# Expert offsets of a routed feed-forward: two in one register, all unpacked from registers loaded ahead of the first tile

## The chip, the cores and the metric

The kernel runs on one core of a Trainium2 chip. The metric is the device time of one execution in microseconds (us), lower is better. TensorE is called PE below, its weight loads PEld, its sequencer's own instructions PEldq; VectorE is DVE, ScalarE is ACT, GpSimd is POOL, SyncE is SP.

## The reference

A decoder layer over x of 32 sequences x 128 tokens x 128 features, all in float32:

```python
x = x + attention(layernorm(x))            # 16 heads of 64, rotary, causal
x = x + cross(layernorm(x), ctx)           # 16 heads of 8, circular correlation, top 4 lags
x = x + ffn(layernorm(x))

def ffn(x):                                 # x: 4096 tokens x 128
    gates = softmax(x @ router_w)           # 14 routed experts
    top_v, top_i = top_k(gates, 2)
    masked = zeros.at[token, top_i].set(top_v); masked /= masked.sum(-1) + 1e-9
    routed = [silu(rms(x) * rw[n] @ w1[n]) @ w2[n] for n in range(14)]   # hidden size 256
    return einsum(routed, masked) + sum of 2 shared experts of the same shape
```

Only the routed experts bear on this change.

## The kernel before, in words

The layer is one program; the engines run their own instruction streams and meet at semaphores. The first 540 us or so are attention and cross attention. Then the routed part works as follows.

- The 32 sequences are taken as two halves of 16. For each half, `plan(h)` on DVE works out to which row of a buffer in memory each token goes for each of its two experts, so that the rows of one expert stand together and start at a multiple of 128. It also works out which expert each of the `TILES = 45` tiles of 128 rows belongs to, as an offset into the weights (expert number times 256), and writes these 45 numbers into `w_offset` (L1125).
- POOL scatters the tokens with indirect DMAs into `x_rows[half]` (L486), 32 of them for a half, and later, when all tiles of a half are stored in `y_rows[half]`, gathers the results back with 32 more (L503). The gathers of half 0 run in four chunks of eight, under the tiles of half 1. Ahead of a chunk of the first half POOL waits until the chunk before it has landed; DVE adds the gathered rows into `xs` with `combine` (L1194), eight to a turn, in the turns 7, 8 and 9 of the tile loop, and the last chunk behind the loop.
- In between, the tile loop goes over `ALL_TILES = 90` tiles, nine to a turn, in slots that are a software pipeline. Slot n on PE transposes the rows of tile n (L1643) and the hidden values of tile n-3 (L1647), then waits for `tile_copied` >= n (DVE has moved slot n-1's transposes out of PSUM: L1181, L1183, L1186 in that order) and for `tile_activated`, then does three matmuls of tile n-1 with the expert's first matrix (L1658 to L1660) and the second matrix of tile n-4 (L1663, four matmul records a slot). ACT applies SiLU (L740) and moves results out (L747). SP loads three tiles at a time from `x_rows` (L342) and stores three to `y_rows` (L347), three slots after their transposes.
- The column of the weights that a tile reads is known only at run time. PE's sequencer holds it in registers: `reg_load` reads numbers from `w_offset` into a row of registers (L1630, TENSOR_LOAD in the trace), `snap` makes each a value that later instructions may use (L1632, register moves, which the trace shows packed as FUSED_REGOPS), and the matmuls with such a value in their address have register instructions of their own ahead of them (FUSED_REGOPS at L1658 and L1663, ALU_OP at L1659).
- `HELD = 48` offsets are loaded ahead of slot 0, by two loads of 24. The other 42 are loaded between slot 48 and slot 49, by two loads of 21, into registers that are free by then. Both the loads and the moves stand in PE's own stream.

Ahead of the tile loop PE waits for the plan of both halves and for the split of `w1` (L1170 on DVE); behind it come the shared experts of three groups of sequences, and the gathers of half 1 run one after the other until the end.

Of the kernel before, what the change touches and what calls it, by code (L numbers as in the profile page):

```python
# [5 lines left out]
ALU = mybir.AluOpType  # L6
# [5 lines left out]
U32 = mybir.dt.uint32  # L12
# [16 lines left out]
HID = 256  # L29
CH = HID // P  # L30
ROUTED, SHARED = 14, 2
# [8 lines left out]
TILES = (HALF * T * TOP_K + ROUTED * (P - 1)) // P  # L40
# [33 lines left out]
    return slice(i * T, (i + 1) * T) if i < PAIRS else slice(EARLY_AT + (i - PAIRS) * HT, EARLY_AT + (i - PAIRS + 1) * HT)  # L74
ALL_TILES = 2 * TILES
LAG = 4
HALF_GROUPS = HALF // G
EARLY = HALF_GROUPS + 1
CROSS = GROUPS + 3
# [29 lines left out]
def decoder_layer(nc, x, ctx_in, wqT, wkT, wv, woT, bq, bk, bv, bo, xwq, xwk, xwv, xwo,  # L109
                  router, rms_w, w1, w2, consts, out):  # L110
    with ExitStack() as ctx:
        def sb(name, shape, dt=F32):
            return ctx.enter_context(nc.sbuf_tensor(name, shape, dt))
# [6 lines left out]
        def bank(b, n=1, lo=0, hi=None):  # L120
            return banks[:, b * BANK + lo:(b + n - 1) * BANK + (BANK if hi is None else hi)]
# [83 lines left out]
        before_h, ones_h = sb("before_h", [P, P], BF16), sb("ones_h", [P, P], BF16)  # L205
# [9 lines left out]
        var_e, shift3 = sb("var_e", [P, B]), sb("shift3", [P, B])  # L215
        dest_f, dest = sb("dest_f", [P, TOP_K, B]), sb("dest", [P, TOP_K, B], U32)
        tile_e = sb("tile_e", [1, ALL_TILES])
        w_offset = sb("w_offset", [1, LAG + ALL_TILES + LAG], U32)

        x_tile = corr_sb[:, 0:TURN * E].rearrange("p (n e) -> p n e", e=E)  # L220
        y_tile = corr_sb[:, TURN * E:2 * TURN * E].rearrange("p (n e) -> p n e", e=E)
# [544 lines left out]
        def _(dve):  # L766
            steps = [0]

            def then(ins):

                steps[0] += 1
                ins.then_inc(dve_step, 1)
                dve.wait_ge(dve_step, steps[0])
# [39 lines left out]
            first, rest = slice(0, XB), slice(XB, B)  # L813
# [106 lines left out]
            def slot(t):  # L920
                if 0 < t and t + 1 < STEPS:
                    rotate(t + 1, 1, 0)
                    rotate(t + 1, 1, 1)
                if 0 <= t - OP_LAG < B:
                    add_heads(t - OP_LAG)
                if OP_LAG <= t and t + XN_AHEAD < B:
                    split_xnT(t + XN_AHEAD)
                if 0 <= t - 1 < STEPS:
                    invert_sums(t - 1, 2)
                if 0 <= t < OP_LAG:  # L930
                    split_xnT(t + XN_AHEAD)
                if 0 <= t < STEPS:
                    find_max(t, 0)
                    find_max(t, 1)
                if t + AHEAD < STEPS:
                    rotate(t + AHEAD, 0, 0)
                    rotate(t + AHEAD, 0, 1)
                if t < 0:
                    rotate(t + AHEAD, 1, 0)
                    rotate(t + AHEAD, 1, 1)  # L940
                if t == 1 - AHEAD:
                    split_xnT(t + XN_AHEAD)
                    fold_wv()
                if t == REST_AT + 1:
                    dve.wait_ge(std_ready, 2)
                    ln1_scales(rest)
                if 0 <= t < STEPS:
                    find_max(t, 2)
                    invert_sums(t, 0)
                    find_max(t, 3)  # L950
                if t == 0:
                    sequences_stats(slice(XB, 2 * XB))
                if t == REST_AT:
                    sequences_stats(slice(2 * XB, B))
                    variances(rest)
                if t == 0:
                    dve.wait_ge(hi_ready, 3)
                    nc.vector.tensor_tensor(wv_lo, bank(EVEN, 2), wv_hi.bitcast(F32), ALU.subtract).then_inc(lo_ready, 1)
                if t == LN2_AT:
                    variances2(first2)  # L960
                if t == LN2_AT + 2:
                    scales2(first2, 1)
                    nc.vector.tensor_scalar(before_h[:], mask_f, 0.0, None, ALU.is_lt)
                    nc.vector.memset(ones_h[:], 1.0)
                    then(nc.vector.memset(w_offset[:], 0))

            first2, last2 = slice(0, LN2_FIRST), slice(LN2_FIRST, B)
            for t in range(-AHEAD, STEPS + 1):
# [130 lines left out]
            def plan(h):  # L1099

                b = slice(h * HALF, (h + 1) * HALF)

                dve.wait_ge(ranked, 2 * (h + 1))
                then(nc.vector.tensor_scalar(count_n[:], bank(COUNT_BANK)[:, 0:ROUTED], float(P - 1), None, ALU.add))
                then(nc.vector.tensor_scalar(count_m[:], count_n[:], 0xFFFF - (P - 1), None, ALU.bitwise_and))
                then(nc.vector.tensor_tensor(spread_e, count_m[:].unsqueeze(1).broadcast_to([P, ROUTED, ROUTED]),
                                             before_e, ALU.mult))
                then(nc.vector.tensor_reduce(begin[:], spread_e, AX_X, ALU.add))

                then(nc.vector.tensor_tensor(  # L1110
                    place[:, b], bank(ROW_BANKS[h])[:, 0:HALF * ROUTED].rearrange("p (b e) -> p b e", e=ROUTED),
                    begin[:].unsqueeze(1).broadcast_to([P, HALF, ROUTED]), ALU.add))
                for k in range(TOP_K):
                    then(nc.vector.tensor_tensor(picks[k][:, b], picks[k][:, b], place[:, b], ALU.mult))
                    then(nc.vector.tensor_reduce(dest_f[:, k, b], picks[k][:, b], AX_X, ALU.add))
                nc.vector.tensor_copy(dest[:, :, b], dest_f[:, :, b]).then_inc(dest_ready, 1)  # L1116

                then(nc.vector.tensor_tensor(end[:], begin[:], count_m[:], ALU.add))
                behind = past[0:1, 0:TILES * ROUTED].rearrange("p (j e) -> p j e", e=ROUTED)
                tiles = tile_e[:, h * TILES:(h + 1) * TILES]  # L1120
                then(nc.vector.tensor_tensor(behind, end[0:1].unsqueeze(1).broadcast_to([1, TILES, ROUTED]),
                                             tile_start[0:1].unsqueeze(2).broadcast_to([1, TILES, ROUTED]), ALU.is_le))
                then(nc.vector.tensor_reduce(tiles, behind, AX_X, ALU.add))
                then(nc.vector.tensor_scalar(tiles, tiles, float(ROUTED - 1), float(HID), ALU.min, ALU.mult))
                nc.vector.tensor_copy(w_offset[:, LAG + h * TILES:LAG + (h + 1) * TILES], tiles).then_inc(plan_ready, 1)  # L1125

            def add_shared(g, b):
                xg = xs[:, bass.ds(g * G * E, G * E)]
# [99 lines left out]
        def _(pe):  # L1228
# [391 lines left out]
                shared(g, 4 + g % 2)  # L1620

            w2_flat = w2_sb.rearrange("p n c e -> p (n c e)")
            HELD = TILES + LAG - 1
            registers = [pe.alloc_register(f"w_offset_{n}") for n in range(HELD)]
            offsets = {}

            def load_experts(first, count):

                for r in range(0, count, count // 2):
                    pe.reg_load(registers[r:r + count // 2], w_offset[0:1, LAG + first + r:LAG + first + r + count // 2])  # L1630
                for r in range(count):
                    offsets[first + r] = pe.snap(registers[r], min_val=0, max_val=(ROUTED - 1) * HID)  # L1632

            def tile_slot(s):

# [14 lines left out]
                if s.at_least(0):  # L1650

                    pe.wait_ge(tile_copied, s.count(0) if s.has(0) or s.has(1) or s.has(2) or s.has(3) else ALL_TILES + 3)
                    if s.at_least(-3):
                        pe.wait_ge(tile_activated, s.count(-3))
                    if s.has(1):
                        h, r = bank(3 + s.k % 3)[:, 0:HID], (s.k - 1) % 3
                        cols = bass.ds(offsets[s.count(-1)], HID)
                        nc.tensor.matmul(h, x_tile_hi[:, r, :], w1_hi[:, cols], start=True, stop=False)  # L1658
                        nc.tensor.matmul(h, x_tile_hi[:, r, :], w1_lo[:, cols], start=False, stop=False)  # L1659
                        last = nc.tensor.matmul(h, x_tile_lo[:, r, :], w1_hi[:, cols], start=False, stop=True)  # L1660
                    if s.has(LAG):
                        for c in range(CH):
                            last = nc.tensor.matmul(bank(3 + s.k % 3)[:, HID:HID + E],  # L1663
                                                    h_tileT[:, (s.k - LAG) % 3, c * P:(c + 1) * P],
                                                    w2_flat[:, bass.ds(offsets[s.count(-LAG)] + c * E, E)],
                                                    start=(c == 0), stop=(c == CH - 1), skip_group_check=True)
                    last.then_inc(tile_multiplied, 1)

            pe.wait_ge(plan_ready, 2)
            pe.wait_ge(w1_split, 2)  # L1670
            pe.wait_ge(shared_added, EARLY)
            load_experts(0, HELD)
            for n in range(ALL_TILES + LAG):
                if n == HELD + 1:
                    load_experts(HELD, ALL_TILES - HELD)
                tile_slot(Tile(n % TURN, n // TURN))

            pe.wait_ge(tile_copied, ALL_TILES + LAG - 1)
# [69 lines left out]
```

## Time and profile before

| | |
|---|---|
| time, median of 3 runs | 775.82 us (772.82 to 778.12) |
| the profiled execution's own time | 773.01 us |
| its span, first to last instruction | 771.2 us |
| mean granted clock of PE | 0.935 |
| PE busy | 650.8 us (84%), PEld 559.5 us (73%) |
| DVE, ACT, POOL busy | 533.6, 451.7, 436.3 us (69%, 59%, 57%) |
| slots of the tile loop | from 598.2 to about 719.5 us |

The execution that was profiled is at the fast end of the runs: 2.81 us under the median. Busy shares are averages over the whole span; the change touches only the stretch from about 588 us on, so the rows below are of that stretch.

### The profile page before, as it was taken

How to read it: one execution, taken by the hardware profiler on the slowest of the kernel's cores; microseconds unless marked ns; L12 is line 12 of the kernel's file. 1: busy time of each engine (PE TensorE's matmuls, PEld its weight loads, DVE VectorE, ACT ScalarE, POOL GpSimd, SP SyncE). 2: the span in 40 equal slices, each digit the busy share in tenths (PEclk: the TensorE clock that was granted, in tenths of full speed). 3: DMA queues.
4: the chain of work that ended last, by engine and by line, in shares of the span. 5: the costliest groups of instructions: out<-in, count | busy, mean ns of one | idle time of the engine just before them, and what ended most of it. 6: DMA issues, size and time to landing. Idle time of an engine off the chain costs nothing.

```text
span 771.2 us, 25543 instructions
## 1 busy us (share of the span) xinstructions
PE 650.8 (84%) x9669; PEld 559.5 (73%) x9669; DVE 533.6 (69%) x1624; ACT 451.7 (59%) x1665; POOL 436.3 (57%) x401
## 2 busy tenths in 40 slices
PE   2678899999999999999968888956992999699950
PEld 1466788888888888888857766746772899599730
DVE  5969789888888888888862178786732666378222
ACT  3258878778778788778786456655322344244410
POOL 2644868668668668667652145520377770464374
PEclk9979999999999999999998999986797899899985
DMA  9960000000000000000000600000011453354322
GB/s 268 266 205 3 4 3 3 3 3 3 3 3 4 3 3 4 3 3 4 3 3 2 209 11 2 2 0 1 21 52 55 135 163 111 86 156 140 110 78 61
DMA packets 58613, 42.27 MB, mean 55 GB/s; under 512 B 5882, under 2 KB 53762, under 8 KB 58500
## 3 DMA queue, kind: packets, MB, share of 16 engines
q1 hardware_dynamic: 53952, 31.17, 14.0%
q0 software_dynamic: 4096, 8.40, 3.7%
q8 instruction: 80, 1.31, 0.7%
q10 hardware_dynamic: 452, 1.13, 0.4%
q14 instruction: 33, 0.27, 0.1%
HBM read 22.59 MB, written 18.09 MB: 53 GB/s over the span
## 4 chain that ended last, share of the span: by engine, by line
PE 65%; POOL 11%; issue 8%; ACT 6%; DVE 6%; DMA 2%; POOLq 0%; SPq 0%; DVEq 0%; ACTq 0%
PE banks L1302 8%; PE banks L1663 5%; PE banks L1345 5%; POOL x_rows L486 4%; PE banks L1257 4%; PE banks L1317 4%; POOL arena_c L503 4%; PE banks L1360 4%; PE banks L1258 3%; PE banks L1259 3%; PE banks L1647 3%; PE banks L1325 3%; PE banks L1658 2%; PE banks L1368 2%; PE banks L1284 2%
## 5 line engine op out<-in xcount | busy, mean ns | idle before, releaser
L559 ACT ACTIVATE arena_b<-banks,negmax 128x128 f32<-128x128 f32 (+1 forms) x512 | 169.0, 369 | 4.8 <-DVE negmax L886 4.8
L406 POOL TENSOR_TENSOR arena_a<-arena_a 128x1024 f32<-128x1024 f32 x64 | 152.8, 2388 | 29.3 <-DVE arena_a L870 29.3
L412 POOL TENSOR_TENSOR arena_b<-arena_b,rsums 128x384 f32<-128x384 f32 x128 | 103.4, 829 | 101.6 <-DVE rsums L896 101.6
L870 DVE TENSOR_TENSOR arena_a<-banks,tabs 128x1024 f32<-128x1024 f32 x128 | 150.7, 1216 | 2.6 <-PE banks L1259 2.4
L559 ACT ACTIVATION_READ_ACCUMULATOR arena_b<-banks,negmax 128x1 f32 x512 | 120.7, 236 | 0.0
L569 ACT ACTIVATE arena_b<-banks 128x384 f32<-128x384 f32 x128 | 56.9, 500 | 74.8 <-PE banks L1345 74.7
L503 POOL DMA_INDIRECT arena_c<-y_rows,dest x64 | 61.5, 961 | 66.7 <-DMA y_rows<-arena_a 42.3
L486 POOL DMA_INDIRECT x_rows<-arena_c,dest x64 | 65.5, 1023 | 50.8 <-DVE dest L1116 31.6
L740 ACT ACTIVATE arena_a<-banks 128x256 f32<-128x256 f32 x90 | 34.7, 385 | 84.5 <-PE banks L1663 65.3
L1302 PE MATMUL banks<-wo_sb,arena_c 128*128 128x128 f32 x512 | 67.8, 289 | 5.8 <-ACT arena_c L577 2.4
L1302 PEld LDWEIGHTS banks<-wo_sb,arena_c 128*128 128x128 f32 x512 | 63.1, 201 | 10.4 <-issue 7.9
L1257 PE MATMUL banks<-xnT_hi,wqk 128*128 128x512 f32 x128 | 61.4, 479 | 8.4 <-DVE arena_a L870 7.0
L881 DVE TENSOR_TENSOR banks<-banks,mask_h 128x256 f32<-128x256 f32 x128 | 53.9, 421 | 17.3 <-PE banks L1325 17.3
L1345 PE MATMUL banks<-cst,arena_b 128*128 128x128 f32 x384 | 56.2, 281 | 5.8 <-DVE xnT_lo L838 2.9
L1181 DVE CAST x_tile_hi<-banks 128x128 fp32r<-128x128 f32 x90 | 26.3, 292 | 48.0 <-PE banks L1647 36.1
L884 DVE TENSOR_REDUCE negmax<-banks 128x2 f32<-128x256 f32 x128 | 54.4, 425 | 4.4
L1663 PE MATMUL banks<-arena_b,arena_a 128*128 x360 | 55.2, 276 | 0.1
L1345 PEld LDWEIGHTS banks<-cst,arena_b 128*128 128x128 f32 x384 | 43.9, 142 | 14.7 <-DVE xnT_lo L838 3.8
L1258 PE MATMUL banks<-xnT_lo,wqk 128*128 128x512 f32 x128 | 52.3, 409 | 0.0
L1259 PE MATMUL banks<-xnT_hi,wqk 128*128 128x512 f32 x128 | 52.3, 409 | 0.0
L1663 PEld LDWEIGHTS banks<-arena_b,arena_a 128*128 128x128 f32 x360 | 48.0, 192 | 0.3 <-issue 0.3
L1643 PE MATMUL banks<-cst,arena_a 128*128 128x128 f32 x90 | 25.4, 285 | 21.9 <-DMA arena_a<-x_rows 14.4
(203 smaller groups left out, 1613.2 us busy)
## 6 DMA issues: line engine op xcount, KB each, us to landing
x_rows<-zeros SPq DMA_DIRECT2D x2, 2880.0 KB, 17.2
arena_a<-x_rows SPq DMA_DIRECT2D x30, 192.0 KB
y_rows<-arena_a SPq DMA_DIRECT2D x30, 192.0 KB, 2.3
xs<-in_x SPq DMA_DIRECT2D x4, 512.0 KB, 11.9
arena_b<-in_w SPq DMA_DIRECT2D x1, 2048.0 KB, 9.6
out_x<-xs SPq DMA_DIRECT2D x8, 256.0 KB, 2.5
x_rows<-arena_c,dest POOLq DMA_INDIRECT x64, 2.2
arena_c<-y_rows,dest POOLq DMA_INDIRECT x64, 2.5
```

Of the source, the lines that this page charges most:

```text
L406: nc.gpsimd.tensor_tensor(qkT[:, s % 2, a], parts[:, m % 2, 0], parts[:, m % 2, 1], ALU.add).then_inc(rope_done, 1)
L412: nc.gpsimd.tensor_tensor(blocks, blocks, rsums[:, t % 2, a].unsqueeze(2).broadcast_to([P, BLOCKS, HT]), ALU.mult)\
L486: nc.gpsimd.indirect_dma_start(out=x_rows[half], out_offset=bass.IndirectOffsetOnAxis(ap=dest[:, k, b:b + 1], axis=0), in_=xr[:, b * E:(b ...
L503: nc.gpsimd.indirect_dma_start(out=back[:, m * E:(m + 1) * E], out_offset=None, in_=y_rows[half], in_offset=bass.IndirectOffsetOnAxis(ap=d ...
L559: last = nc.scalar.activation(probs[:, t % 2, a, stretch(n)], bank(S_BANK + a)[:, stretch(n)], ACT.Exp, bias=negmax[:, a, n:n + 1], accum_ ...
L870: nc.vector.tensor_tensor(parts[:, m % 2].rearrange("p u h (n t) -> p (u h) n t", t=2 * T)[:, two], raw.unsqueeze(1).broadcast_to([P, 2, G ...
L1257: nc.tensor.matmul(bank(QK_BANK + h), hi, xnT_hi[:, g % 2], start=True, stop=False)
L1258: nc.tensor.matmul(bank(QK_BANK + h), hi, xnT_lo[:, g % 2], start=False, stop=False)
L1259: nc.tensor.matmul(bank(QK_BANK + h), lo, xnT_hi[:, g % 2], start=False, stop=True).then_inc(qk_projected, 1)
L1302: last = nc.tensor.matmul(bank(heads_bank(b))[:, 0:E], headsT[:, g % 2, c, n * T:(n + 1) * T], wo_sb[:, c, :], start=(c == 0), stop=(c == ...
L1345: last = nc.tensor.transpose(bank(EVEN + a % 2)[:, n * P:(n + 1) * P], probs[:, t % 2, a, n * P:(n + 1) * P], ident)
L1663: last = nc.tensor.matmul(bank(3 + s.k % 3)[:, HID:HID + E], h_tileT[:, (s.k - LAG) % 3, c * P:(c + 1) * P], w2_flat[:, bass.ds(offsets[s. ...
```

## The change: what it does

- `w_offset` has 45 entries in place of 98. `plan(0)` writes none; `plan(1)` writes for each n the number offset(n + 45) * 4096 + offset(n) with one `scalar_tensor_tensor`. `plan_ready` is counted to 1.
- PE loads all 45 of these ahead of slot 0, by three loads of 15. No load stands in the loop, and no register moves are made of them.
- In each slot that has a tile, ahead of the matmul at L1658 and behind its two waits, one register operation takes the offset out of the pair: a mask with 4095 for the tiles 0 to 44, a right shift by 12 for the tiles 45 to 89. Its result goes into a register of its own, which `snap(..., donate=True)` takes over.
- The memset of `w_offset` at L965 is gone.

```diff
-        w_offset = sb("w_offset", [1, LAG + ALL_TILES + LAG], U32)
+        w_offset = sb("w_offset", [1, TILES], U32)
...
-                    nc.vector.memset(ones_h[:], 1.0)
-                    then(nc.vector.memset(w_offset[:], 0))
+                    then(nc.vector.memset(ones_h[:], 1.0))
...
-                nc.vector.tensor_copy(w_offset[:, LAG + h * TILES:LAG + (h + 1) * TILES], tiles).then_inc(plan_ready, 1)
+                if h == 1:
+
+                    nc.vector.scalar_tensor_tensor(w_offset[:], tiles, float(PAIR), tile_e[:, 0:TILES], ALU.mult, ALU.add)\
+                        .then_inc(plan_ready, 1)
...
-            HELD = TILES + LAG - 1
-            registers = [pe.alloc_register(f"w_offset_{n}") for n in range(HELD)]
+            pairs = [pe.alloc_register(f"w_offsets_{n}") for n in range(TILES)]
             offsets = {}
 
-            def load_experts(first, count):
-
-                for r in range(0, count, count // 2):
-                    pe.reg_load(registers[r:r + count // 2], w_offset[0:1, LAG + first + r:LAG + first + r + count // 2])
-                for r in range(count):
-                    offsets[first + r] = pe.snap(registers[r], min_val=0, max_val=(ROUTED - 1) * HID)
+            def unpack(n):
+
+                one, both = pe.alloc_register(f"w_offset_{n}"), pairs[n % TILES]
+                if n < TILES:
+                    pe.reg_alu(one, both, PAIR - 1, ALU.bitwise_and)
+                else:
+                    pe.reg_alu(one, both, PAIR.bit_length() - 1, ALU.logical_shift_right)
+                offsets[n] = pe.snap(one, donate=True, min_val=0, max_val=(ROUTED - 1) * HID)
...
                     if s.has(1):
+                        unpack(s.count(-1))
                         h, r = bank(3 + s.k % 3)[:, 0:HID], (s.k - 1) % 3
...
-            pe.wait_ge(plan_ready, 2)
+            pe.wait_ge(plan_ready, 1)
             pe.wait_ge(w1_split, 2)
             pe.wait_ge(shared_added, EARLY)
-            load_experts(0, HELD)
+            for n in range(0, TILES, TILES // 3):
+                pe.reg_load(pairs[n:n + TILES // 3], w_offset[0:1, n:n + TILES // 3])
             for n in range(ALL_TILES + LAG):
-                if n == HELD + 1:
-                    load_experts(HELD, ALL_TILES - HELD)
                 tile_slot(Tile(n % TURN, n // TURN))
```

## Rows read from the trace of the kernel before

**Rows 1.** The chain that ended last, 640 to 680: start us, us, what.

```profile
656.81 0.44 PE banks L1663 x4
657.25 7.53 issue
664.79 0.47 PE banks L1643
...
666.32 0.85 PE banks L1663 x4
...
668.40 0.44 PE banks L1663 x4
...
671.90 0.44 PE banks L1663 x4
```

**Rows 2.** Lines L1630 and L1632, 586 to 594, then 656 to 666: ns min/median/max, starts.

```profile
L1630 PEldq TENSOR_LOAD <-w_offset x2: 1672/1802/1932, 588.4 to 590.4; - x2
L1632 PEldq FUSED_REGOPS  x5: 145/175/187, 592.1 to 593.1; - x5
...
L1630 PEldq TENSOR_LOAD <-w_offset x2: 1644/3513/5382, 656.6 to 658.3; - x2
L1632 PEldq FUSED_REGOPS  x5: 43/175/180, 663.7 to 664.7; - x5
```

**Rows 3.** Three stretches: length, PE, PEld, DVE, ACT, POOL busy, PEclk, DMA share, GB/s.

```profile
645.00:656.80 11.80, 11.80 (x100) 11.23 (x99) 7.93 (x30) 5.53 (x20) 0.00 (x0) 1.00 0.42 120
656.80:664.80 8.00, 0.47 (x6) 0.28 (x4) 0.34 (x2) 0.55 (x2) 3.06 (x4) 0.79 0.24 66
664.80:676.00 11.20, 11.20 (x80) 10.73 (x81) 6.50 (x24) 3.87 (x14) 7.45 (x8) 0.85 0.33 89
```

**Rows 4.** The timeline, PEld and DVE, 653 to 657: start us, us, engine, line.

```profile
653.74 0.19 PEld L1658 LDWEIGHTS banks<-wqk,x_tile_hi 128*128 128x128 f32 x1 [0.18 <-issue]
...
654.88 0.19 PEld L1658 LDWEIGHTS banks<-wqk,x_tile_hi 128*128 128x128 f32 x1
...
655.68 0.14 PEld L1643 LDWEIGHTS banks<-cst,arena_a 128*128 128x128 f32 x1
655.71 0.28 DVE L1186 TENSOR_TENSOR x_tile_lo<-banks,x_tile_hi 128x128 fp32r<-128x128 f32 x1
...
656.13 0.19 PEld L1658 LDWEIGHTS banks<-wqk,x_tile_hi 128*128 128x128 f32 x1
...
656.32 0.29 DVE L1181 CAST x_tile_hi<-banks 128x128 fp32r<-128x128 f32 x1 [0.32 <-PE banks L1647]
...
656.86 0.28 DVE L1186 TENSOR_TENSOR x_tile_lo<-banks,x_tile_hi 128x128 fp32r<-128x128 f32 x1
```

**Rows 5.** Lines L1658 (606 to 656.3) and L1659 (all): PE's register instructions.

```profile
L1658 PEldq FUSED_REGOPS  x42: 42/42/42, 606.6 to 656.0; - x42
...
L1659 PEldq ALU_OP  x90: 32/32/42, 599.5 to 716.1; - x90
```

**Rows 6.** The chain ahead of the first tile, 580 to 600.

```profile
595.53 2.60 DMA arena_a<-x_rows
...
598.17 0.49 PE banks L1643
```

**Rows 7.** The timeline of POOL and DVE in the second half of the loop and behind it.

```profile
660.83 0.98 POOL L503 DMA_INDIRECT arena_c<-y_rows,dest  x1 [25.91 <-DMA y_rows<-arena_a]
...
693.36 0.95 POOL L503 DMA_INDIRECT arena_c<-y_rows,dest  x1 [0.30 <-issue]
696.59 0.95 POOL L503 DMA_INDIRECT arena_c<-y_rows,dest  x1 [2.28 <-DMA arena_c<-y_rows,dest]
...
722.84 0.95 POOL L503 DMA_INDIRECT arena_c<-y_rows,dest  x1 [16.41 <-DMA y_rows<-arena_a]
...
706.33 0.35 DVE L1194 SCALAR_TENSOR_TENSOR xs<-arena_c,best_n,xs  x1
```

**Rows 8.** What writes `w_offset` on DVE.

```profile
L1125 DVE CAST w_offset<-tile_e x2: 174/175/176, 551.4 to 568.2; 1x45 uint32<-1x45 f32 x2
L965 DVE MEMSET w_offset<- x1: 140/140/140, 404.2 to 404.2; 1x98 uint32 x1
```

More of the change, by code:

```diff
@@ L76 @@
 LAG = 4
+PAIR = 4096
+assert ROUTED * HID <= PAIR
 HALF_GROUPS = HALF // G
```

## The prediction

> **What bounds the kernel now.** I went from the whole to the place. The chain that ended last runs, from about 540 us on, through POOL's scatters, then through the tile loop on PE, then through POOL's gathers of half 1 to the end; so every microsecond that the tile loop loses or gains should arrive at the end, if nothing else is late next. In the middle of that loop the chain holds one piece that is no work at all: 7.53 us of "issue", from 657.25 to 664.79, between the last matmul of slot 48 and the first of slot 49 [rows 1]. "Issue" says only that no semaphore released it, so I looked for what PE's sequencer did in that time: the two register loads of L1630, which start at 656.6 and 658.3 and take 1.644 and 5.382 us, and behind them five packed register moves of L1632 from 663.7 to 664.7 [rows 2]. 1.64 + 5.38 + about 1.0 accounts for all of it. The sequencer had put the matmuls of slot 48 into PE's queue before it took up the load (it starts at 656.6, the last four matmuls at 656.81), which is why 8.1 us of sequencer show as 7.53 us of idle PE.
>
> The stretches tell what this drags behind it: PE is busy for 11.80 of 11.80 us ahead of the gap at a granted clock of 1.00, for 0.47 of 8.00 us in it, and behind it the clock of the next 11.2 us is 0.85 [rows 3], the mean of 1.2 GHz at first and 2.4 GHz after. The slots show the price: the second-matrix matmuls start at 656.81 (slot 48), 666.32 (49), 668.40 (50) and 671.90 (53) [rows 1].
>
> Elsewhere the loop has a steady pace. 42 slots between 606.6 and 656.0 give 49.4 / 41 = 1.205 us a slot [rows 5]. What sets that pace matters for the cost side. PE looks fully busy, but each slot's first weight load at L1658 comes a fixed time behind the end of DVE's L1186: 655.71 + 0.28 = 655.99, then 656.13, 0.14 us later [rows 4]. Take the round trip: weight load at L1658 at 654.88, the next slot's transposes at 655.68, DVE's L1181 at 656.32, end of L1186 at 656.86 + 0.28 = 657.14, and 0.13 to 0.14 us to the weight load of the slot after next. That is 2.39 to 2.40 us for two slots, the same as 656.13 - 653.74 = 2.39 [rows 4], and as 2 x 1.205. So two round trips, one over the even and one over the odd slots, set the pace, and not the matmuls alone; the register instruction of 42 ns at L1658 [rows 5] lies inside the 0.14 us, on the path.
>
> **The change, part by part.** All sums are against the profiled execution: 773.01 us, span 771.2, so 1.8 us around the span, which I leave as it is.
>
> *The two loads and 42 moves in mid loop go.* From slot 48 to slot 53 the second-matrix matmuls take 671.90 - 656.81 = 15.09 us; five slots at 1.205 are 6.03. The difference, 9.06, say 9.1 us, is the whole price: about 7.7 of idle and 1.4 of slots at the lower clock. Gain 9.1 us. In it is the one load of 5.382 us beside three of 1.644 to 1.932 [rows 2]; were it an accident of this execution, 5.38 - 1.67 = 3.7 us of the gain would not be there in others, leaving 5.4. I take it as regular, because this execution of 773.01 us is near the fastest of the three runs (772.82) and none lies 3.7 us below it.
>
> *Three loads of 15 in place of two of 24 ahead of slot 0.* The first load starts at 588.4 and the moves end near 593.25 [rows 2]; the first tile's rows land at 598.13, and PE starts at 598.17 [rows 6]. Loads of 24 and 21 registers cost nearly the same (1.67 and 1.64), so three of 15 are about 3 x 1.65 = 5.0 us, at most 3 x 1.93 = 5.8, until 593.4 to 594.2; the 48 moves (about 1.1 us) go. The cover is the scatter and load of the first tile, with 4 us to spare. Cost 0. Without that cover it would be the excess over 9.7 us (588.4 to 598.17).
>
> Rule against row: at 24 registers in 1.67 us the trace has 70 ns a register, and a fixed part on top can't be told from it. The Trainium skill, "Runtime: NRT & Kernel Launch", section on instruction fetch mechanics, puts a register load at about 200 ns a register even in bulk. By the page the 45 registers would be an estimate of 9.0 us, which still ends under the first tile, and the 42 of mid loop 8.4 us against 7.03 measured; the trace does not agree for three of its four loads, and the rows stand.
>
> *One register operation per tile.* It stands behind the two waits of a slot and ahead of the matmul at L1658, so it lies on both round trips. It is not in the trace; the bounds are these. Packed with the two operations that are there: ten moves take about 175 ns, the last packet of two takes 43 [rows 2], so 132 / 8 = 17 ns more each. By itself: an ALU_OP is 32 ns [rows 5], and the step from one packet to the next (592.1 to 593.1 in four steps, 250 ns for 175 ns of work) leaves some 60 to 75 ns between [rows 2], so up to 105 ns. Below zero it can't come, as nothing is taken from that place. I take 17, because the moves of different `snap` calls were packed together when they stood side by side, and this operation stands next to the address operations of L1658. A delay of d on a round trip of two slots is d/2 a slot: 90 x 17 / 2 = 0.8 us; the other end 90 x 105 / 2 = 4.7 us.
>
> *DVE.* The cast in `plan(0)` (0.17 us) and a memset (0.14 us) go; in `plan(1)` a `scalar_tensor_tensor` on 45 elements stands for a cast of 0.175 us [rows 8]. They are issued behind the `dest` that POOL waits for, and both plans (551.4, 568.2) are 20 us and more ahead of the first load at 588.4. No wait becomes later: `plan_ready` at 1 is reached by the same instruction as 2 was. 0 us.
>
> *What is late next.* DVE's combine of chunk 2 in slot 81 needs gathers that don't move: the first issue at 660.83 waits for a store of slot 48, ahead of the stall. The last gather of chunk 2 is issued at 693.36 and has landed at about 696.55, as the next issue at 696.59 shows; the combine comes at 706.33 [rows 7]. Slack 9.7 us, against a shift of 8.3. Chunks 0 and 1 have more, chunk 3 is combined behind the loop. Just enough: 0 us, and it caps what can be gained at 9.7. Behind the loop POOL waits for the last store (722.84, 16.41 us idle before it) and then issues 32 gathers back to back; all of this moves with the loop.
>
> Sum: -9.1 + 0.8 = -8.3. The profiled execution would be 764.7 us. The median of the runs is 775.82, 2.8 above it; taken from that, 767.5 us, which I forecast.
>
> **The rivals.**
>
> *The long load was an accident.* For: three loads of the same kind are 1.64 to 1.93. Against: no run is 3.7 us under the profiled one, and the long one began as a store and a load of tiles were issued, as in every execution. Gain 5.4, cost 0.8: 771.2.
>
> *The register operation stands alone* and costs up to 105 ns with its step. For: at L1659 a single one does stand alone. Against: there it has no neighbour. Cost up to 4.7: 771.4.
>
> *The loads show at the front.* If a load up there takes the rate of the long one, 5382 / 21 = 256 ns a register, 45 take 11.5 us, until 599.9, 1.8 us behind 598.17: net -6.5, 769.3. Against: both loads up there were quick, with POOL's scatters in flight as they will be.
>
> *DVE's wait for the gathers takes over.* If chunks come later because tile traffic lies over them from the first (they had PE's pause for themselves until 664.8), each 1 us past the margin of 1.4 costs 1 us. I price 3 us of delay: 1.6 lost, 769.1.
>
> *The unpacking costs more than the stall: slower.* If the sequencer, to write a register that a queued matmul's address came from, must let PE's queue run dry, each slot loses the run-ahead. The price from which it decides is 9.1 us / 45 = 202 ns a slot on the round trips. A drained queue would lay bare what PE now has in hand. The shorter of two neighbouring slots, 654.88 - 653.74 = 1.14 us [rows 4], bounds PE's own work from above; with a weight load of 0.14 and the 0.14 from release to weight load bared on top [rows 4] a slot is 1.42, 90 x 0.215 = 19 more, less 9.1: about 786. Against: register instructions at L1658 stand in each slot already and the pace is that of the DVE round trip.
>
> *It doesn't do what it says:* the registers don't hold 45 values and some loads come back into the loop. 776.
>
> **How the numbers follow.** Forecast 0.59; accident 0.15; operation alone 0.10; loads at the front 0.04; gathers 0.06; slower 0.04; nothing 0.02. The lower end is the profiled execution less the full 9.1 (763.9), a little under: 763.5. The upper end takes in the accident and the lone operation at 771.2 and 771.4 with little more, 772.0. Outside stay slower, nothing, both bad halves together and the tail of the run-to-run spread (772.82 to 778.12): about 2 in 10. 1%, about what can be told from no change, is 7.76 us, or 768.1: the forecast lies just beyond it. Of its 0.59 I give 0.43 to beyond, and 0.04 of the others: faster 0.47, within 1% 0.49, slower 0.04.
>
> **What would show it.** No TENSOR_LOAD behind 594, and no "issue" piece of microseconds in the loop's chain; granted clock 1.00 from 604 to the loop's end; three loads between 588.4 and 594.2; the register instruction at L1658 at 59 ns in place of 42, and a pace of 1.205 + 0.009 = 1.214 us a slot; the weight load behind L1186 by 0.15 to 0.16; POOL's first gather still at about 660.8 and the combine of chunk 2 about 698, 1.4 us behind its landing; the first gather of half 1 at about 714.5. It is wrong if the pace is over 1.25, if DVE waits for gathers in slot 81, or if other executions of before prove to lack the long load.

## The result, and the profile after

| | changed kernel | before |
|---|---|---|
| median | 767.37 us (764.81 to 769.45, 8 runs) | 773.04 us (769.95 to 778.12, 8 runs) |
| ratio of the runs | 0.9924, 95% interval 0.9895 to 0.9953 | |
| the profiled execution | 766.10 us, span 764.3 | 773.01 us, span 771.2 |
| mean granted clock of PE | 0.944 | 0.935 |

The change makes the kernel faster by 0.76%, 5.7 us between the medians. In a later set of runs on another chip the same code gave 767.27 us against 771.18, ratio 0.9949 (0.9933 to 0.9966), 3.9 us. So the gain is some 4 to 6 us, where 8.3 were forecast. The forecast of 767.5 us lies on the measured 767.37 only because it was taken from the three runs known then, with a median of 775.82; eight runs of before have 773.04. That the time came out is luck: an error in the base and one in the gain cancel.

The chain that ended last holds no long "issue" piece in the loop any more; where before had 7.53 us between slot 48 and slot 49 [rows 1], slots follow each other. It holds a new piece instead, 5.00 us of a tile load, with PE standing for some of it. The chain of the changed kernel, 658 to 670 (start us, us, what):

```profile
659.26 0.45 PE banks L1669 x4
...
660.52 0.46 PE banks L1669 x4
...
662.79 5.00 DMA arena_a<-x_rows
667.79 0.14 issue
667.92 0.30 PE banks L1648
```

The busy times by stretch answer to [rows 3]: the granted clock is 1.00 where it was 0.79 and 0.85 (columns: PE, PEld, DVE, ACT, POOL busy, PEclk, DMA share, GB/s).

```profile
644.00:657.50 13.50, 13.50 (x111) 12.67 (x111) 9.01 (x33) 5.96 (x23) 0.00 (x0) 1.00 0.41 118
657.50:664.80 7.30, 7.30 (x62) 6.95 (x60) 4.92 (x18) 3.35 (x13) 3.02 (x4) 1.00 0.43 109
664.80:676.00 11.20, 10.34 (x85) 9.74 (x85) 6.75 (x25) 4.78 (x18) 6.36 (x7) 1.00 0.55 141
```

The sequencer's own instructions, by line, answer to [rows 2] and [rows 5]. All loads are ahead of the loop, but two of the three take 3.84 and 3.89 us for 15 registers, longer than the 1.67 and 1.93 us of before for 24. The first takes 1.91. The mask of the tiles 0 to 44 (L1634) is an instruction of its own; the shift of the tiles 45 to 89 (L1636) is packed with the address operations into one of 69 to 75 ns, where two alone take 42 (L1664, first half).

```profile
L1679 PEldq TENSOR_LOAD <-w_offset x3: 1910/3838/3890, 585.9 to 591.8; - x3
L1634 PEldq ALU_OP  x45: 36/36/42, 596.9 to 652.4; - x45
L1636 PEldq FUSED_REGOPS  x45: 69/73/75, 653.7 to 708.9; - x45
L1664 PEldq FUSED_REGOPS  x45: 37/42/42, 597.0 to 652.5; - x45
```

The timeline shows what this does to the step from the end of DVE's L1190 to the weight load at L1664, which was 0.13 to 0.14 us [rows 4]: 645.85 + 0.28 to 646.36 is 0.23 us in the first half, 673.85 + 0.28 to 674.29 is 0.16 us in the second. The pace went up by more than was forecast: 41 weight loads at L1664 from 604.5 to 655.1 are 50.6 / 40 = 1.265 us a slot with the mask, and 27 from 669.5 to 701.1 are 31.6 / 26 = 1.215 with the shift (before: 1.205). The prediction said 1.214 and named a pace over 1.25 as a sign that it is wrong; in the first half that sign is there.

```profile
645.85 0.28 DVE L1190 TENSOR_TENSOR x_tile_lo<-banks,x_tile_hi 128x128 fp32r<-128x128 f32 x1
646.36 0.19 PEld L1664 LDWEIGHTS banks<-wqk,x_tile_hi 128*128 128x128 f32 x1
...
673.85 0.28 DVE L1190 TENSOR_TENSOR x_tile_lo<-banks,x_tile_hi 128x128 fp32r<-128x128 f32 x1
674.29 0.19 PEld L1664 LDWEIGHTS banks<-wqk,x_tile_hi 128*128 128x128 f32 x1
```

```profile
L1664 PEld LDWEIGHTS banks<-wqk,x_tile_hi x41: 186/186/187, 604.5 to 655.1; 128*128 128x128 f32 x41
L1664 PEld LDWEIGHTS banks<-wqk,x_tile_hi x27: 186/186/188, 669.5 to 701.1; 128*128 128x128 f32 x27
```

At both ends of the loop, the chain (first three rows) and the timeline of POOL and DVE (the others) answer to [rows 6, 7]. The last load ends at 591.8 + 3.89 = 595.7, the first tile has landed at 593.01 + 2.49 = 595.50, and PE starts behind both. The gathers begin at 660.86, as before. Chunk 2 has landed when the next gather is issued, 697.80, which is 1.2 us later than the 696.59 of before; its combine is at 698.50, so 0.7 us of the margin were left.

```profile
593.01 2.49 DMA arena_a<-x_rows
595.50 0.23 issue
595.74 0.46 PE banks L1648
```

```profile
660.86 0.98 POOL L505 DMA_INDIRECT arena_c<-y_rows,dest  x1 [28.43 <-DMA y_rows<-arena_a]
...
697.80 0.95 POOL L505 DMA_INDIRECT arena_c<-y_rows,dest  x1 [1.84 <-DMA arena_c<-y_rows,dest]
...
715.87 0.95 POOL L505 DMA_INDIRECT arena_c<-y_rows,dest  x1 [8.32 <-DMA y_rows<-arena_a]
...
698.50 0.35 DVE L1198 SCALAR_TENSOR_TENSOR xs<-arena_c,best_n,xs  x1
```

The two profiled executions differ by 6.9 us of span, and not all of that is the change. From the first to the last weight load of the expert matmuls before took 599.5 to 716.0, 116.5 us; after takes 597.1 to 709.0, 111.9 us: 4.6 us come from the loop. The other 2.4 us were there when the loop began (595.74 against 598.17 [rows 6]). The granted clock differs in two stretches long before it. In before:

```profile
404.00:412.00 8.00, 7.69 (x162) 7.29 (x162) 1.83 (x9) 3.02 (x13) 1.61 (x2) 0.79 0.01 2
505.00:515.00 10.00, 5.89 (x25) 4.70 (x24) 7.25 (x43) 4.36 (x9) 1.06 (x1) 0.66 0.00 0
```

and in the changed kernel:

```profile
404.00:412.00 8.00, 7.27 (x168) 6.37 (x168) 3.01 (x14) 4.34 (x19) 1.62 (x2) 1.00 0.01 2
505.00:515.00 10.00, 5.86 (x30) 5.13 (x30) 7.44 (x42) 6.13 (x13) 1.06 (x1) 0.83 0.00 0
```

This is chance, and not the missing memset. The changed kernel itself, profiled again in e10 below, has 0.79 and 0.66 in these stretches, as before has here, and its first weight load of the expert matmuls is at 599.0; e2 below, which is before with its memset, has 1.00 and 0.83, and its first is at 597.7. So the length of the loop is the better measure of the change. It was 116.5 us in before, 111.9 in the changed kernel and 110.9 (599.0 to 709.9) in e10: 4.6 and 5.6 us of gain, as the medians say. Runs of one kernel differ by 4 to 8 us, and such differences have to be taken out before two traces are compared.

### The profile page after: what moved, and what is told of

It reads as the page before. It is cut to its first block, busy times and chain, and to the rows that moved or that the text cites. A ratio compares the mean times of both kernels' runs of the same rounds, so it can differ in the third digit from the quotient of the medians.

```text
span 764.3 us, 25576 instructions
## 1 busy us (share of the span) xinstructions
PE 650.2 (85%) x9669; PEld 556.7 (73%) x9669; DVE 533.1 (70%) x1622; ACT 451.8 (59%) x1665; POOL 436.2 (57%) x401
## 3 DMA queue, kind: packets, MB, share of 16 engines
q0 software_dynamic: 4096, 8.40, 3.9%
## 4 chain that ended last, share of the span: by engine, by line
PE 63%; POOL 11%; issue 8%; ACT 7%; DVE 6%; DMA 4%; SPq 0%; POOLq 0%; DVEq 0%; ACTq 0%
PE banks L1306 8%; PE banks L1349 5%; PE banks L1669 4%; POOL x_rows L488 4%; PE banks L1261 4%; PE banks L1321 4%; POOL arena_c L505 4%; PE banks L1364 4%; PE banks L1263 3%; PE banks L1262 3%; PE banks L1329 3%; PE banks L1652 2%; PE banks L1664 2%; DMA arena_a<-x_rows 2%; PE banks L1372 2%
## 5 line engine op out<-in xcount | busy, mean ns | idle before, releaser
L488 POOL DMA_INDIRECT x_rows<-arena_c,dest x64 | 65.4, 1022 | 50.8 <-DVE dest L1117 31.6
L1306 PEld LDWEIGHTS banks<-wo_sb,arena_c 128*128 128x128 f32 x512 | 62.0, 199 | 10.7 <-issue 8.1
L1198 DVE SCALAR_TENSOR_TENSOR xs<-arena_c,best_n,xs 128x128 f32<-128x128 f32 (+1 forms) x64 | 19.3, 347 | 35.7 <-DMA arena_c<-y_rows,dest 35.7
```

What stands on the lines that cost most here:

```text
L488: nc.gpsimd.indirect_dma_start(out=x_rows[half], out_offset=bass.IndirectOffsetOnAxis(ap=dest[:, k, b:b + 1], axis=0), in_=xr[:, b * E:(b ...
L1306: last = nc.tensor.matmul(bank(heads_bank(b))[:, 0:E], headsT[:, g % 2, c, n * T:(n + 1) * T], wo_sb[:, c, :], start=(c == 0), stop=(c == ...
```

## The experiments

Each is timed against before on its own chip; the first four shared one chip and one set of runs of before, the next four another, the last three a third.

**e1: the unpacking taken off the path.** On top of the changed kernel:

```diff
-                        unpack(s.count(-1))          # ahead of the matmul at L1664
...
                     last.then_inc(tile_multiplied, 1)
+                if s.count(0) < ALL_TILES:
+                    unpack(s.count(0))
```

> The changed kernel, but each tile's offset is taken out of its pair at the end of the slot before, behind that slot's matmuls of the second matrix, where PE's sequencer has work queued and waits for nothing. Round-trip theory (a register operation between DVE's last copy and the weight load at L1664 costs half its step in each slot, and costs nothing elsewhere): the weight load comes 0.13 to 0.14 us behind DVE's L1190 again, the pace returns from about 1.24 to 1.205 us a slot in the first half, and the kernel is 2.5 to 3.5 us faster than the changed one. Rival (the lost time lies with tile loads that land late, whatever PE does): the pace without those waits is the same as in the changed kernel, and the time too, within 1 us.

Measured: 763.08 us (761.29 to 766.46), before 772.19, ratio 0.9891 (0.9861 to 0.9922). The same masks and shifts are issued, and the weight load stands where it did in before: 645.77 + 0.28 to 646.18 is 0.13 us. 39 weight loads from 604.0 to 649.7 give 45.7 / 38 = 1.203 us a slot, as before had 1.205. The loop, 596.8 to 704.3, is 107.5 us long.

```profile
645.77 0.28 DVE L1190 TENSOR_TENSOR x_tile_lo<-banks,x_tile_hi 128x128 fp32r<-128x128 f32 x1
646.18 0.19 PEld L1663 LDWEIGHTS banks<-wqk,x_tile_hi 128*128 128x128 f32 x1
...
L1634 PEldq ALU_OP  x45: 36/36/42, 595.5 to 649.0; - x45
L1663 PEld LDWEIGHTS banks<-wqk,x_tile_hi x39: 186/186/190, 604.0 to 649.7; 128*128 128x128 f32 x39
```

What follows: the 9.1 us of the stall arrive, as near as the runs can tell, once nothing is added to the round trip. The medians differ by 772.19 - 763.08 = 9.1, with an interval of 6.0 to 10.7 by the ratio, and the loop is 116.5 - 107.5 = 9.0 us shorter. DVE now waits for chunk 2 of the gathers, for 0.62 us: the rival that the prediction called "DVE's wait for the gathers takes over" begins about here.

```profile
694.80 0.35 DVE L1198 SCALAR_TENSOR_TENSOR xs<-arena_c,best_n,xs  x1 [0.62 <-DMA arena_c<-y_rows,dest]
```

**e2: only the unpacking, on the kernel before.** The loaded numbers are moved as before, and the mask is applied in the slot.

```diff
                     if s.has(1):
+                        pe.reg_alu(masked_off, loaded[s.count(-1)], 4095, ALU.bitwise_and)
+                        offsets[s.count(-1)] = pe.snap(masked_off, donate=True, min_val=0, max_val=(ROUTED - 1) * HID)
```

> The kernel before, with its own loads and the stall in mid loop, plus one mask with 4095 per tile behind the two waits (the values stay the same). Round-trip theory, with a mask that stands alone and a step of 97 ns as in the changed kernel's trace: 90 x 97 / 2 = 4.4 us slower than before, pace 1.253 us a slot. By the price that the prediction took, 17 ns: 0.8 us slower, pace 1.214. Rival (late tile loads): no change.

Measured: 776.66 us (776.05 to 780.35) against 772.19, ratio 1.0070 (1.0044 to 1.0095): 4.5 us slower. 40 packets from 606.2 to 655.0 are 48.8 / 39 = 1.251 us a slot.

```profile
L1658 PEldq ALU_OP  x90: 36/36/42, 597.4 to 718.8; - x90
L1662 PEldq FUSED_REGOPS  x40: 42/42/42, 606.2 to 655.0; - x40
```

What follows: a register operation of 36 ns that stands alone on the round trip costs 4.5 us / 90 = 50 ns a slot, half of the 0.10 us by which it moved the weight load in the changed kernel (0.23 against 0.13). The loop of this execution, 597.7 to 719.0, is 4.8 us longer than that of before. The model of two round trips holds; the price that I put into it did not.

**e3: the stall put back.**

```diff
             for n in range(ALL_TILES + LAG):
+                if n == 49:
+                    for r in (15, 30):
+                        pe.reg_load(pairs[r:r + 15], w_offset[0:1, r:r + 15])
                 tile_slot(Tile(n % TURN, n // TURN))
```

> The changed kernel with two register loads of 15 put back between slot 48 and slot 49 (they read the same pairs again). If loads in mid loop were the cost of before: idle PE of 3 to 9 us there, plus 1 to 1.5 us of slots at the lower clock; 5 to 10 us slower than the changed kernel. If the long load of before was an accident, near the lower end: 1.65 x 2 + 1.4 - 0.5 of run-ahead = 4.2 us. Rival (the stall only gave time to tile loads and gathers, which else wait themselves): under 3 us slower.

Measured: 775.17 us (772.89 to 778.42), ratio 1.0046 (1.0027 to 1.0065) against before, so 8 us above the changed kernel (767.3). The chain has the piece again. The granted clock behind it is 0.50, the lower of the two levels, and slots 49 and 50 take 2.4 and 2.1 us (663.66 to 666.03 to 668.16). The last two rows are busy times by stretch, with the granted clock behind those of the five engines:

```profile
L1683 PEldq TENSOR_LOAD <-w_offset x2: 3563/3722/3882, 656.1 to 660.0; - x2
656.75 6.91 issue
663.66 0.45 PE banks L1648
...
666.03 0.21 PE banks L1648
...
668.16 0.21 PE banks L1648
...
663.60:666.00 2.40, 2.34 (x11) 2.37 (x12) 0.82 (x3) 0.00 (x0) 1.79 (x3) 0.50 0.20 55
666.00:668.10 2.10, 2.10 (x12) 2.10 (x11) 0.82 (x3) 0.55 (x2) 1.49 (x3) 0.50 0.13 33
```

What follows: loads in mid loop are the cost; nothing soaks them up. 30 registers take 7.4 us here where before took 7.0 for 42, so a load's time does not go by its size alone. The starts of the loads set me on a track: those from byte 0, 16, 112 and 208 of `w_offset` were short, those from 60, 120 and 292 long, in each of the traces read so far.

**e4: an unpacking that is packed.**

```diff
-                    pe.reg_alu(one, both, PAIR - 1, ALU.bitwise_and)
+                    pe.reg_alu(one, both, PAIR, ALU.python_mod)
```

> The changed kernel with a remainder by 4096 in place of the mask with 4095 for the tiles 0 to 44. If the mask's cost is that it is not packed with the address operations of L1664, and a remainder is packed as the shift is (one packet of about 70 ns): the weight load comes 0.17 us behind DVE's L1190 in both halves, the pace of the first half drops from 1.24 to about 1.22, and the kernel is 1 to 2 us faster than the changed one. Rival (the operation itself is dear, packed or not): no change.

Measured: 764.55 us (763.93 to 766.18), ratio 0.9905 (0.9879 to 0.9931). In place of a mask and a packet there is one packet, of 81 ns (median), and 645.87 + 0.28 to 646.32 is 0.17 us:

```profile
L1634 PEldq FUSED_REGOPS  x45: 70/81/89, 598.0 to 652.2; - x45
...
645.87 0.28 DVE L1190 TENSOR_TENSOR x_tile_lo<-banks,x_tile_hi 128x128 fp32r<-128x128 f32 x1
646.32 0.19 PEld L1664 LDWEIGHTS banks<-wqk,x_tile_hi 128*128 128x128 f32 x1
```

What follows: whether an operation joins the packet beside it depends on which operation it is. A mask does not, a remainder and a shift do. Expected were 45 x (0.10 - 0.04) / 2 = 1.4 us. The ratio is below those of the two sets of the changed kernel (0.9924 and 0.9949) by 1.5 and 3.4 us; with the first of them the intervals overlap. The loop is 109.3 us long (598.1 to 707.4); less what PE waited for late tile loads (0.4 us here, 1.7 and 0.2 in the two profiles of the changed kernel) it is 1.3 to 1.8 us shorter than theirs.

**e5: the same registers, loaded from aligned places.** The 45 pairs stand in three groups of 15 that start at entry 0, 16 and 32.

```diff
-                pe.reg_load(pairs[n:n + TILES // 3], w_offset[0:1, n:n + TILES // 3])
+                pe.reg_load(pairs[n:n + TILES // 3], w_offset[0:1, n // 15 * 16:n // 15 * 16 + TILES // 3])
```

> The changed kernel; only the place of the 45 pairs in w_offset differs: three groups of 15, each starting at a multiple of 16 entries (64 bytes), so that the loads of 15 registers read from byte 0, 64 and 128 in place of 0, 60 and 120. The registers are the same. Alignment theory (so far loads from byte 0, 16, 112 and 208 took 1.64 to 1.97 us for 15 to 24 registers, those from 60, 120 and 292 took 0.25 us a register): the second and third load drop from 3.84 and 3.89 us to under 1.9 each, and the last load ends about 4 us sooner. The time falls by 0 to 0.5 us only, as the first tile lands just as the loads end. Rival (the registers' own numbers, or what else goes on at that time, make a load long): the loads stay at 3.8.

Measured: 768.38 us (764.62 to 769.06), ratio 0.9931 (0.9907 to 0.9955), no different from the changed kernel's. The loads, in two overlapping windows:

```profile
L1681 PEldq TENSOR_LOAD <-w_offset x2: 1661/1782/1902, 589.6 to 591.6; - x2
L1681 PEldq TENSOR_LOAD <-w_offset x2: 1661/1724/1787, 591.6 to 593.3; - x2
```

What follows: 3.84 and 3.89 us became 1.66 and 1.79 with the same registers, at the same place of the program, under the same scatters. The place in `w_offset` decides. And 4 us less up front bring nothing to the end: the cover that the prediction named, the first tile's scatter and load, is there.

**e6: before, with its long load aligned.** 42 as 20 + 22 in place of 21 + 21.

> The kernel before, with the 42 offsets of mid loop loaded as 20 + 22 in place of 21 + 21, so that the second load reads from byte 288 (a multiple of 16) and not 292. Alignment theory: the second load takes about 1.7 us in place of 5.38, the idle time of PE falls from 7.5 to about 3.9 us, and the kernel is 3.5 to 4 us faster than before. Rival (the long load comes from the DMA traffic that starts there): it stays at 5.4 us, and the time is the same as before.

Measured: 768.68 us (767.48 to 770.40) against 772.57, ratio 0.9942 (0.9920 to 0.9964).

```profile
L1631 PEldq TENSOR_LOAD <-w_offset x2: 1375/1811/2247, 656.8 to 658.2; - x2
657.46 4.12 issue
```

What follows: 7.53 - 4.12 = 3.4 us of before's stall were due to one load that began at byte 292 (5.38 us then, 2.25 now). The DMA traffic that starts there was still there: SP issued a store and a load at 658.05 and 658.80, as at 657.87 and 658.62 in before. The medians differ by 3.9 us, so moving one cut by one entry gives much of what the whole change did.

**e7: tile loads issued ahead of the stores** (SP's order written out, each load about a slot sooner), on the changed kernel.

> The changed kernel, with SP's order turned round and written out: each load of three tiles is issued ahead of the store it stood behind, some 1.2 us sooner. If tile loads that land late cost the changed kernel time (three waits of PE in its trace, about 2 us in all), these waits go and the kernel is 1 to 2.5 us faster than the changed one. Rival (they are chance, one or none in other executions, or the store that is now later is needed): within 1 us.

Measured: 766.35 us (763.90 to 768.90), ratio 0.9920 (0.9894 to 0.9945). Who waited for tile loads between 590 and 722 (total us, times, longest; the longest is the first tile), first in the changed kernel:

```profile
PE banks L1648 <- DMA arena_a<-x_rows: 16.1, 4, 14.4
```

and in this one:

```profile
PE banks L1642 <- DMA arena_a<-x_rows: 14.4, 1, 14.4
```

The three waits, 16.1 - 14.4 = 1.7 us, are gone from this execution, but the time doesn't tell the two kernels apart, so what they cost on average stays open. They come without the unpacking too: e6, which has none, has two late tile loads, 1.4 us, in its trace.

```profile
PE banks L1644 <- DMA arena_a<-x_rows: 15.7, 3, 14.3
```

**e8: both findings together**, e1 and e5.

> The changed kernel with both findings: offsets taken out of their pairs at the end of the slot before, and the pairs placed so that every load starts at a multiple of 64 bytes. Against the kernel with the first alone (763.1 us, 0.989 of before) 0 to 0.5 us better; against before 9 to 9.5 us, ratio about 0.988. Rival (the loads up front were not exposed at all): the same as with the first alone.

Measured: 763.03 us (760.40 to 763.75) against 772.57, ratio 0.9865 (0.9840 to 0.9890). The alignment adds nothing that can be told beside e1's 763.08. This beats both kernels: about 4 us under the changed one, 9.5 under before.

**e9: what a register load costs.** Twelve further loads ahead of slot 0.

> The changed kernel with twelve more register loads behind its three, ahead of slot 0, which read the same pairs into the same registers again. As first entry and count: (0,1) (1,1) (0,4) (1,4) (0,8) (0,12) (0,15) (1,14) (2,13) (3,12) (4,11) (8,7). Theory from the loads so far: one access costs 0.25 to 0.28 us; from a start at a multiple of 16 bytes (entry 0, 4, 8) one access fetches four registers, and what is left over, and every register of a load that starts elsewhere, is an access of its own. So 0.27, 0.26, 0.28, 1.0, 0.55, 0.83, 1.6, 3.6, 3.3, 3.1, 1.3, 1.05 us. Rival (a fixed part of about 1.4 us on an aligned load): 1.4 us and more for each of those at entry 0. The whole starts its tile loop some 15 us later; its time says only that.

The time, 778.85 us in one run, holds these loads. Only eight loads of the fifteen stand in the trace (those whose registers a later load writes whole are not there). Each row below has two of them; L1681 is the new line:

```profile
L1679 PEldq TENSOR_LOAD <-w_offset x2: 3820/3917/4014, 587.1 to 591.2; - x2
L1681 PEldq TENSOR_LOAD <-w_offset x2: 1618/2580/3542, 595.1 to 596.7; - x2
L1681 PEldq TENSOR_LOAD <-w_offset x2: 3067/3132/3196, 600.3 to 603.6; - x2
L1681 PEldq TENSOR_LOAD <-w_offset x2: 1157/1240/1322, 606.7 to 608.1; - x2
```

In order: 15 registers from byte 60 and from 120, 4.01 and 3.82 us; 15 from byte 0, 1.62; 14 from 4, 3.54; 13 from 8, 3.20; 12 from 12, 3.07; 11 from 16, 1.32; 7 from 32, 1.16. What follows: the forecasts 1.6, 3.6, 3.3, 3.1, 1.3 and 1.05 hold within 0.11 us, and a fixed part of 1.4 us is out (seven registers take less than that). Of the short loads at entry 0 and 1 the trace shows nothing.

**e10: the changed kernel again.**

> The changed kernel itself, beside the next one on the same chip. Its median again 5 to 6 us under before (ratio 0.992 to 0.993). The profile shows which parts of the first are chance: if the tile loads that landed late (three in the first profile) are chance, their number differs; the loads up front take 1.9, 3.8 and 3.9 us again, and the masks and shifts put the weight load 0.23 and 0.16 us behind DVE again.

Measured: 767.27 us (766.46 to 769.32) against 771.18. Ratio 0.9949 (0.9933 to 0.9966), 3.9 us and not the 5 to 6 expected; the interval, 2.6 to 5.2 us, just reaches them. One tile load was late, by 0.2 us in all, in place of three:

```profile
PE banks L1648 <- DMA arena_a<-x_rows: 14.6, 2, 14.4
```

**e11: e8 with e7's order.**

> The best so far (offsets taken out at the end of the slot before, pairs aligned) with SP's loads of tiles issued ahead of the stores, written out. If late tile loads take time in some executions of the best: its median falls by up to 1 us and its runs lie closer together. Rival (there are none, as in the profile of the best): the same time, 763 us, ratio about 0.987.

Measured: 763.48 us (761.74 to 765.45), ratio 0.9896 (0.9878 to 0.9914). The rival holds: no better than e8.

## Why the prediction was right or wrong

- **The stall, 9.1 us: right.** e1 brings 9.1 us with it gone (9.0 in the loop of its trace), and e3 gives 8 back with two loads in its place. The granted clock from 644 to 676 is 1.00, as said.
- **The long load is regular: right, for a reason I didn't have.** I argued from the spread of the runs. e2 repeated it in the same place (5.38 us from 658.6), and e6 took 3.4 us of the stall away by a start at a multiple of 16 bytes. That a load of 24 registers costs nearly what one of 21 costs was read as "size hardly matters", and carried over to the three loads of 15. Those took 1.91 + 3.84 + 3.89 = 9.6 us, not about 5.0, because I did not look at where each load starts. That this cost next to nothing is luck: the cover was 9.7 us, and PE started 0.23 us behind the first tile's landing. The rival "the loads show at the front" had this rate, for all 45 registers, and was given 0.04; two of the three loads took it. Here the Trainium skill, "Runtime: NRT & Kernel Launch", on instruction fetch mechanics, with its 200 ns a register (which it gives for the register loads that the runtime adds; these are the kernel's own), was nearer to these two loads (256 and 259 ns a register) than my rows; the aligned load of 24 at 70 ns a register is far below it.
- **One register operation per tile, 0.8 us: this step failed.** It cost about 45 x (0.10 + 0.03) / 2 = 2.9 us; by the ratios e1, which has it off the path, is 2.5 and 4.5 us below the two sets of the changed kernel. The halving on the round trip was right (e2: 4.5 us where 90 x 0.10 / 2 gives 4.5), the price of d was not. I took 17 ns because moves had been packed, and the rival with the operation alone, up to 105 ns, was given 0.10. The mask stands alone and moves the weight load by 0.10 us; the shift is packed but costs 0.03 us and not 0.017. The mask was within the bounds, and the pick between them was wrong: what the rows showed was that moves are packed, not that any operation is.
- **Gathers, DVE, POOL behind the loop: right, with less room than said.** The first gather is at 660.86 (660.8 said), the first of half 1 at 715.87 (714.5 said), and there is no new wait on DVE. But the combine of chunk 2 had 0.7 us to spare where 1.4 was said, as the gathers landed 1.2 us later; with e1's shorter loop DVE does wait.
- **Not foreseen: tile loads that land late.** 1.7 us in the first profile, 0.2 in e10's; what makes them late stays open. Loop of the first profiled execution: 116.5 - 9.1 + 2.9 + 1.7 = 112.0, measured 111.9. Of e10's: 116.5 - 9.1 + 2.9 + 0.2 = 110.5, measured 110.9.
- **The base.** 775.82, the median of three runs, was 2.8 us above that of eight. From 773.04 the same sum gives 764.7, 2.6 us below the measured 767.37; the operation per tile, priced 2.1 us too low, is the largest part of that.

## What to carry to other kernels

Ahead of a loop paced by a round trip between two engines, look at what stands between a wait and the instruction it guards: 36 ns of register work there cost 50 ns a slot, and nothing that could be measured when it was issued a slot earlier, behind queued matmuls. When an instruction of the same kind takes 1.6 us in three places and 5.4 in a fourth, compare its operands before calling it an accident. And take the base of a forecast from many runs, or forecast the difference.

## What the runs showed of the hardware

In these traces the time of a register load by PE's sequencer goes by the address it starts from. From a start at a multiple of 16 bytes, four registers at a time cost about 0.275 us (20 registers 1.375 us, 24 in 1.67) and the rest of a load about that each (15 = 3 x 4 + 3: 1.62 to 1.79; the first load of a series 0.2 more, 1.90 and 1.91). From any other start, 4, 8, 12, 60, 120 or 292 here, every register costs 0.25 us (21 in 5.38, 15 in 3.84, 14 in 3.54). The one that fits badly is 22 registers from byte 288, 2.25 us where 7 steps give 1.9. A bitwise mask was not packed with its neighbours into one instruction of the sequencer (36 ns, and 42 for the packet beside it), while moves (42 in five packets), a shift (one packet of 69 to 75 ns) and a remainder (70 to 89 ns) were.
